# Score parts in DRAM: four slots read as overlapping ranges instead of six rows, and SyncE's attention loops written out

**Profiler page.** How to read it: one execution, slowest core, us unless ns; L and a number is a source line. 1 busy time by engine, 2 the same in 40 slices (tenths; PEclk the granted TensorE clock), 3 DMA queues, 4 the chain that set the end, 5 groups by cost and what they waited for, 6 DMA issues and landing times.

```text
span 1131.3 us, 24359 instructions
## 1 busy us (share of the span) xinstructions
PE 1012.3 (89%) x7436; PEld 528.8 (47%) x7436; DVE 822.7 (73%) x2698; ACT 676.9 (60%) x1289; POOL 478.9 (42%) x629
## 2 busy tenths in 40 slices
PE   3876999996999999969898999999899999999996
PEld 2541333345887333445574222222599887222221
DVE  4445689993555999883237999999655545999993
ACT  2653477771223777845553588888422223888996
POOL 5646455650000777541125644444000000777990
PEclk9886589998999999998999799999999999999999
DMA  8355012225885322243543121222588886233102
GB/s 262 111 204 188 21 63 72 75 61 152 211 213 139 87 71 79 58 141 107 177 158 136 35 69 54 69 72 65 158 218 215 223 220 166 82 94 91 42 18 75
DMA packets 130661, 134.41 MB, mean 119 GB/s; under 512 B 17408, under 2 KB 97792, under 8 KB 130560
## 3 DMA queue, kind: packets, MB, share of 16 engines
q1 hardware_dynamic: 124416, 120.58, 37.2%
q0 software_dynamic: 6144, 12.60, 3.7%
HBM read 80.69 MB, written 49.81 MB: 115 GB/s over the span
## 4 chain that ended last, share of the span: by engine, by line
PE 30%; DVE 14%; ACT 4%; issue 2%; SPq 2%; DMA 1%; POOL 0%; ACTq 0%; DVEq 0%
DVE dump L1310 12%; PE ps L1144 6%; PE ps L1134 6%; PE ps L1019 5%; PE ps L1059 4%; ACT PT L821 3%; PE ps L986 2%; PE ps L912 2%; PE ps L923 2%; PE ps L1004 1%; SPq L339 1%; PE ps L1126 1%; PE ps L893 1%; SPq L329 0%; ACT PT L729 0%
## 5 line engine op out<-in xcount | busy, mean ns | idle before, releaser
L821 ACT ACTIVATE PT<-ps 128x512 f32<-128x512 f32 x832 | 449.6, 602 | 98.7 <-PE ps L1059 91.2
L1310 DVE CUSTOM_DVE_ANT_0 dump<-ps,zero 128x512 bf16<-128x512 f32 x512 | 322.5, 683 | 6.2 <-PE ps L986 5.8
L986 PE MATMUL ps<-Ks,Qs 48*128 48x512 bf16 (+3 forms) x1024 | 308.1, 364 | 7.0 <-DVE mx L1310 5.0
L1059 PE MATMUL ps<-Qs,Ks 50*128 50x512 bf16 (+3 forms) x1024 | 271.0, 350 | 20.9 <-ACT PT L821 15.1
L1019 PE MATMUL ps<-PT,Vs 128*32 128x512 f32 (+2 forms) x2560 | 242.9, 462 | 4.0 <-ACT PT L821 1.4
L1310 DVE CUSTOM_DVE_ANT_0 dump<-ps,cst 128x512 bf16<-128x512 f32 (+3 forms) x512 | 223.2, 483 | 23.7 <-PE ps L986 19.3
L851 ACT ACTIVATE PT<-PT 128x1024 f32<-128x1024 f32 x62 | 65.5, 1057 | 185.4 <-DVE PT L1409 185.4
L1059 PEld LDWEIGHTS ps<-Qs,Ks 50*128 50x128 bf16 x1024 | 66.4, 95 | 233.0 <-ACT PT L821 178.6
L1409 DVE TENSOR_TENSOR PT<-ps,we 128x1024 f32<-128x1024 f32 x62 | 75.9, 1225 | 97.7 <-PE ps L1134 97.7
L611 POOL COPY Vs<-v_sb 128x128 f32<-128x128 f32 x64 | 18.9, 296 | 262.4 <-DMA ys_d<-ye 261.7
L1134 PE MATMUL ps<-xeT,we 128*128 128x256 f32 x496 | 121.3, 388 | 4.0 <-DVE xeT L1401 2.2
(11 more groups left out here) (169 smaller groups left out, 1063.5 us busy)
## 6 DMA issues: line engine op xcount, KB each, us to landing
we<-in_e_dram SPq DMA_DIRECT2D x62, 320.0 KB, 3.7
Qs<-qk_d SPq DMA_DIRECT2D x128, 96.0 KB
Ks<-qk_d SPq DMA_DIRECT2D x128, 96.0 KB
we<-in_e_dram SPq DMA_DIRECT2D x39, 258.0 KB, 2.8
xe<-xs_d SPq DMA_DIRECT2D x62, 128.0 KB, 3.2
ys_d<-ye SPq DMA_DIRECT2D x62, 128.0 KB, 3.5
xs_d<-zero SPq DMA_DIRECT2D x14, 512.0 KB, 6.5
qk_d<-part SPq DMA_DIRECT2D x16, 384.0 KB, 3.0
```

The source lines that it names most:

```text
L821: act.activation(dst, src, ACT.Exp, scale=SCALE[L]).then_inc(s["exp_done"], 1)
L986: mm = pe.matmul(ps[:, bank, 0:keys], Qs[r, g, h % 2, qt * P:(qt + 1) * P], Ks[r, g, h % 2, 0:keys], start=True, stop=True)
L1059: mm = pe.matmul(ps[:, bank, c0:c0 + 512 - q0], Ks[r, g, h % 2, kt * P:(kt + 1) * P], Qs[r, g, h % 2, q0:], start=True, stop=True, skip_gr ...
L1310: dve.tensor_tensor_reduce(dump[:, n % 4, 0:N], ps[:, 3 + (at - 1) % 3, 0:N], extra, 1.0, -3.0e38, ALU.add, ALU.max, mx[:, g, h, qt:qt + 1 ...
```

**Starting point.**

- time, median of 3 runs: 1128.08 us (1121.9 to 1129.94)
- profiled execution, its own time: 1133.13 us
- its span in the profile: 1131.3 us
- mean granted clock of TensorE: 0.95
- busy: PE, DVE, ACT, POOL: 1012.3, 822.7, 676.9, 478.9 us
- DMA moved: 134.41 MB, 119 GB/s
- layer 0 projection, about 30 to 110 us: PE 57.67 us busy, ACT 40.34, DMA share 0.53, 178 GB/s, clock 0.82
- layer 1 projection, about 527 to 610 us: PE 75.32 us busy, ACT 43.18, DMA share 0.53, 181 GB/s, clock 0.97

**Reference program.**

```python
xn = _layernorm(x)
s = attention0(xn)            # rope, causal softmax(Q K^T * 8**-0.5) V, then wo
g = silu(moe0(xn))            # argmax of 8 experts, layernorm, 128 -> 512 relu -> 128
x = x + s * g
xn = _layernorm(x)
s = attention1(xn)            # no mask, scale 128**-0.5, v = k
g = silu(moe1(xn) + shared(xn))   # top 2 of 8 experts with gelu, and one shared expert
x = x + s * g
```

**Change tried.** In DRAM each side has four slots for a batch instead of six rows of parts: Q holds p1 p1 p2 p3, K holds p3 p2 p1 p1. A load reads Q's 48 rows as three ranges of two slots that start one slot apart (p1 p1, p1 p2, p2 p3), and K's as two ranges of three slots (p3 p2 p1, p2 p1 p1), so the source of the load is an access pattern that overlaps itself and has one dimension more. SyncE's loop over the middle batches of each attention half becomes straight code, with constant addresses and wait values in place of registers.

```diff
-PLACES = (((0, 1, 3), (3, 2, 2), (4, 1, 1)),
-          ((2, 1, 3), (1, 4, 2), (0, 1, 1)))
+SLOTS = 4
+PLACES = (((0, 2), (2, 1), (3, 1)),
+          ((2, 2), (1, 1), (0, 1)))
+
+WINDOWS = ((3, 2), (2, 3))
...
-        qk_d = [dram(f"qk_d{L}", [2, NB, 6 * DH, H, TB * P], BF16) for L in (0, 1)]
+        qk_d = [dram(f"qk_d{L}", [2, NB, SLOTS, DH, H, TB * P], BF16) for L in (0, 1)]
...
                 def save_parts(b, par):
                     for i in (0, 1):
-                        dst = qk_d[L][i, bass.ds(b, 1)].rearrange("o (c d) h t -> (o d h) c t", c=6)
+                        dst = qk_d[L][i, b].rearrange("c d h t -> (d h) c t")
                         for k in range(3):
                             sp.wait_ge(s[f"p{k + 1}_{i}"], b + 1)
-                            first, by, n = PLACES[i][k]
+                            first, n = PLACES[i][k]
                             src = parts[par][k][:, i, :].unsqueeze(1).broadcast_to([P, n, TB * P])
-                            sp.dma_start(dst[:, first:first + by * (n - 1) + 1:by, :], src).then_inc(s[f"out_{par}"], 16)
+                            sp.dma_start(dst[:, first:first + n, :], src).then_inc(s[f"out_{par}"], 16)
...
                 def load(b, g):
 
                     wait(sp, s["exp_done"], last_exp * (4 * b + g - 3))
-                    bb = bass.ds(b, 1)
                     for dstk, i in ((Qs, 0), (Ks, 1)):
+                        times, n = WINDOWS[i]
                         for h in (0, 2):
-                            src = qk_d[L][i, bb, :, g * G + h:g * G + h + 2, :].rearrange("o r h t -> (o r) h t")
+                            head = qk_d[L][i, b, 0, 0, g * G + h]
+                            src = bass.AP(tensor=head.tensor, offset=head.offset,
+                                          ap=[[DH * H * TB * P, times], [H * TB * P, n * DH], [TB * P, 2], [1, TB * P]])
                             sp.dma_start(dstk[half_rows(h, KS), g, :, :], src).then_inc(s[f"ld{g}"], 16)
...
-                    batch(b0)
-                    with sp.Fori(b0 + 1, b0 + HALF - 1) as b:
+                    for b in range(b0, b0 + HALF):
                         batch(b)
-                    batch(b0 + HALF - 1)
```

**Forecast.** It took most of the span as bound by TensorE, with VectorE beside it, and the change as acting on the two projections: 1128 - 3 (layer 0) - 1 (layer 1) = 1124 us, 1114 to 1132 for 8 times in 10.

**Effect.** The edit cost 12.3% of the run time.

| | before | after |
|---|---|---|
| time, median | 1129.01 us (1121.9 to 1137.43, 4 runs) | 1269.28 us (1259.61 to 1275.42, 4 runs) |
| profiled execution, its span | 1131.3 us | 1267.4 us |
| mean granted clock of TensorE | 0.950 | 0.883 |
| written to HBM | 49.81 MB | 41.42 MB |

The ratio of the times is 1.1231, with a 95% interval of 1.1126 to 1.1337: 12% slower. First the kernel before; the columns are named in the first line, the last ones are TensorE's granted clock, the share of the 16 DMA engines and GB/s.

What follows compares the result with a forecast made beforehand.

Steps and rivals of the forecast that it cites:

- The loads keep their 96 KB each and their count: Loads of Q and K parts: size and number stay unchanged, with no time counted for them in the main sum.
- 0 us for the attention: Attention stages: SyncE drops a few register instructions, but no engine waits long for SyncE there, so 0 us.
- The strongest way to be slower: Each layer's 16 first loads: issue from 0.42 to 1.0 us adds 9 us, about 1143 us; slower by over 1%: 0.10.
- layer 0's lighter stores: Layer 0's projection, ScalarE waiting for free parts: 0.4 us less a batch from a lighter queue, 3 us over seven batches.
- way to be faster: Stores' bandwidth, not latency, closes ScalarE's 26.5 us of waits: half go, about 1113 us; faster by over 1%: 0.20.
- 1 us less in layer 1: Start of layer 1's projection: lighter stores take about 1 us off SyncE's issues and the landing.
- 4 us forecast for the lighter stores: Both projections: 3 us in layer 0 and 1 us in layer 1, taken from 1128 us.
- 0 us for written-out loops: SyncE's unrolled attention loops: a few register instructions fewer, counted as 0 us.

**Why the prediction was wrong.**

The prediction was 1124 us, with 1114 to 1132 us as its range; the kernel took 1269.28 us, 12% more than the 1129.01 us before.

**The main cause.** The load's source became 3 x 16 rows for Q and 2 x 24 rows for K in place of 48 rows, and here the outermost dimension set how many DMA engines a load ran on: 3 and 2 engines instead of 16. The small packets show it, 17,408 before and 13,952 after, a difference of exactly 128 x 13 + 128 x 14. The same slots and the same overlapping reads with 16 rows outermost took 1127.12 us (ratio to the kernel before 0.9982, 0.9939 to 1.0024). The kernel before with a gap among its stored rows (and the parts' places permuted to suit it), so that every load's source is 2 x 24 rows, took 1349.97 us in its one run. Of the 136.1 us by which the profiled span grew, 100.0 are in the four attention stages: 48.2 us there are new idle time of TensorE, which waited for small copies that stood behind the late loads, and 51.8 us are more busy time for the same work at a lower granted clock. Another 32.5 are in the two projections, where SyncE was held up at a row of 16 loads and the stores behind them landed late.

**The step that failed.** The prediction's "The loads keep their 96 KB each and their count" was taken to mean that they keep their cost. Bytes and count did stay; the number of engines that carry them did not. The prediction then let the change act on the projection stages alone and counted 0 us for the attention, since no engine waited long for SyncE there. That was so in the kernel before, but the copies of row maxima that TensorE needs at the start of a group are issued right behind the loads. The four loads of a group landed a median 10.3 us after the first was issued, instead of 3.9 us, in groups that had lasted about 10.3 us. In 52 of 64 groups the copies were issued with loads in flight, and landed 3.6 us after the last issue at the median, 0.7 us behind the loads, where they had taken 1.1 us. With the same loads issued behind the copies instead, the copies took 1.1 us again, while TensorE waited for the loads and the kernel took 1650.15 us (one run). TensorE's waits for these copies rose from 2.7 to 113 us counted over weight loads and matmuls, 48 us of it on the matmuls, and its idle time in the attention rose by 48 us.

**The strongest way to be slower named the smaller place and another mechanism.** It was a longer issue because of the added dimension, 1.0 us instead of 0.42, worth 9 us in each layer's projection; it had nothing for the attention. The median issue rose only to 0.74 (Q) and 0.62 us (K), and with 16 rows outermost the issue took 0.59 us, which the whole kernel's time did not show. But where 16 loads stood in a row, single issues rose to 3.61 us, and the store after them took 7.10 us to land instead of 3.84. That row took 7.3 us in layer 1 before, 11.0 us with the added dimension on 16 engines, 19.7 us in the changed kernel and 24.8 us with every load on 2 engines, so most of the delay came with the few engines and not with the dimension. ScalarE's longest wait for a part buffer in layer 0 went from 8.2 to 26.4 us. The two projection stages became 14.3 and 18.2 us longer, more than the 9 us of the prediction's alternative.

**What it did to the clock.** Of the 136.1 us by which the span grew, 54.1 are TensorE's busy time for the same matmuls. The mean granted clock fell from 0.950 to 0.883, in layer 0's first attention from 0.85 to 0.71, and it was back at 0.952 in the kernel with 16 rows outermost. No run changed the clock by itself; that it fell in runs where TensorE waited more (0.95, 0.88, 0.85 and 0.77 at 1131, 1267, 1348 and 1648 us of span) is an observation. The prediction had no term for it.

**Of its own small terms, one fits and one does not.** With the loads back on 16 engines they can be seen without the main effect. The prediction gave 3 us to layer 0's lighter stores, from a landing of 3.0 us for 384 KB against 2.6 for 128 KB. In that run layer 0's projection ended at 99.5 us instead of 101.9, and ScalarE's waits for part buffers fell from 26.5 to 24.0 us. The size fits; the landings fell by more than was reckoned, to 2.2 us for 256 KB and 2.0 for 128 KB, and the waits by less. So the prediction's way to be faster, in which half of the 26.5 us go (about 1114 us by its terms, where it wrote 1113), did not come about either. Its 1 us less in layer 1 did not appear: that projection was 1.4 us longer in the profiled execution, 100.2 instead of 98.8, with the row of 16 loads alone 3.7 us longer. The whole kernel was 3 us faster in the medians, near the 4 us forecast for the lighter stores, but its interval does not separate that from zero. The 0 us for written-out loops held too: alone they gave 1127.37 us, ratio 0.9967 (0.9937 to 0.9998).

**What to carry to other kernels.**

When a transfer's pattern is rewritten, look at the size of its outermost dimension as well as at bytes, rows and dimensions: with 3 or 2 there, in this kernel, a load of 96 KB lost 13 or 14 of its 16 DMA engines, and putting 16 outermost gave all of it back. Here a free order of rows made that possible, since both operands of a matmul may permute the contracted rows alike. And a transfer that nobody waits for can still set when small, urgent ones behind it on its queue land (here 0.7 us after it); ask what is issued next, and how much of a period the transfer can take before that is late.

**What the runs showed of the hardware.**

- The count of packets under 512 B told how many engines the loads used: it moved by 3456 and by 3584, in both cases the exact number of engines left out, summed over the loads.
- With few engines in use, the mean DMA share falls (0.21 to 0.15 in layer 0's first attention) while late loads hold up what TensorE waits for: a low share of 16 engines is no sign that DMA is idle where it matters.
- SyncE's issue is not a fixed cost: 0.62 to 0.74 us for these loads at the median, up to 3.61 us when 16 of them follow each other; with 16 rows outermost 0.59 us, and 1.75 us at most.
- The last of four copies of 2 KB landed 1.1 us after its issue ended with no load in flight, and 3.6 us after it behind loads that ran on 3 and 2 engines.
